# Two-layer post-norm kernel on eight cores: VectorE, SP and GpSimd orders in the feed-forward stage, and another tail

**Trace summary.** How to read it: one execution, slowest core, us unless ns; L and a number is a source line. 1 busy time by engine, 2 the same in 40 slices (tenths; PEclk the granted TensorE clock), 3 DMA queues, 4 the chain that set the end, 5 groups by cost and what they waited for, 6 DMA issues and landing times.

```text
span 360.6 us, 6460 instructions; the slowest of 8 cores (358.7 to 360.6 us)
## 1 busy us (share of the span) xinstructions
PE 344.5 (96%) x2167; PEld 283.5 (79%) x2167; DVE 272.5 (76%) x470; ACT 226.7 (63%) x462; POOL 174.1 (48%) x280
## 2 busy tenths in 40 slices
PE   7999999999999999999999999999999998978993
PEld 5787888887677888888677898988888878867983
DVE  3768655555889888986799999999999657464645
ACT  4867566557566565654977685584884865746641
POOL 2037744444336657657663285484572763205222
PEclk9999999999999999999999999999999998999999
DMA  6995001112102131137405152423424413233011
GB/s 180 309 324 179 31 32 30 31 29 60 58 3 58 61 87 31 41 81 175 145 1 103 47 114 62 96 80 93 96 57 119 105 57 75 58 97 67 31 54 63
DMA packets 54947, 30.84 MB, mean 86 GB/s; under 512 B 35585, under 2 KB 44417, under 8 KB 54914
## 3 DMA queue, kind: packets, MB, share of 16 engines
q1 hardware_dynamic: 54914, 30.43, 31.5%
HBM read 22.03 MB, written 8.39 MB: 84 GB/s over the span
## 4 chain that ended last, share of the span: by engine, by line
PE 47%; DVE 26%; issue 7%; DMA 5%; POOL 5%; ACT 4%; SPq 4%; DVEq 0%; POOLq 0%; ACTq 0%
PE psum_k L404 5%; DVE area L1086 4%; PE psum_k L407 4%; PE psum_k L406 4%; PE psum_q L404 4%; PE psum_q L406 4%; PE psum_q L407 4%; PE psum_v L404 4%; PE psum_v L406 3%; PE psum_v L407 3%; DVE stats L1054 3%; DVE q_prod L1018 3%; PE psum_o L404 2%; DVE area_r L1098 2%; DMA y_mid<-y_blocks 2%
## 5 line engine op out<-in xcount | busy, mean ns | idle before, releaser
L1273 POOL TENSOR_TENSOR area<-area 128x256 f32<-128x256 f32 x32 | 24.1, 774 | 50.1 <-DVE area L988 50.1
L1330 POOL TENSOR_SCALAR var_eps<-mean_var 128x1 f32<-128x1 f32 x32 | 10.8, 337 | 75.9 <-DVE mean_var L1056 73.5
L404 PE MATMUL psum_q<-wa_hi,key_hi 128*128 128x256 f32 x128 | 37.4, 292 | 5.2 <-DVE wa_lo L1093 5.2
L772 ACT ACTIVATE wa_hi<-area 128x512 fp32r<-128x512 f32 x32 | 19.6, 626 | 29.3 <-DVE area L1086 29.3
L404 PE MATMUL psum_v<-wa_hi,area_r 128*128 128x512 f32 (+1 forms) x92 | 36.9, 401 | 0.0
L406 PE MATMUL psum_q<-wa_lo,key_hi 128*128 128x256 f32 x128 | 36.8, 287 | 0.0
L407 PE MATMUL psum_q<-wa_hi,key_lo 128*128 128x256 f32 x128 | 36.7, 287 | 0.0
L406 PE MATMUL psum_v<-wa_lo,area_r 128*128 128x512 f32 (+1 forms) x92 | 35.5, 386 | 0.0
L407 PE MATMUL psum_v<-wa_hi,area_r 128*128 128x512 f32 (+1 forms) x92 | 35.4, 385 | 0.0
L404 PEld LDWEIGHTS psum_q<-wa_hi,key_hi 128*128 128x128 f32 x128 | 25.1, 196 | 6.5 <-issue 6.5
L1273 POOL TENSOR_TENSOR q_ring<-area 128x256 f32<-128x256 f32 x32 | 23.9, 767 | 13.0 <-DVE area L988 13.0
(11 more groups left out here) (184 smaller groups left out, 1046.6 us busy)
## 6 DMA issues: line engine op xcount, KB each, us to landing
area<-x_T SPq DMA_DIRECT2D x16, 256.0 KB, 2.7
x_res<-x SPq DMA_DIRECT2D x16, 256.0 KB, 3.2
y_mid<-y_blocks SPq DMA_DIRECT2D x64, 64.0 KB
area<-y_mid SPq DMA_DIRECT2D x64, 64.0 KB, 2.8
out<-area SPq DMA_DIRECT2D x15, 256.0 KB, 2.7
y<-w_kqv SPq DMA_DIRECT2D x8, 256.0 KB, 6.6
y<-w_ffn SPq DMA_DIRECT2D x6, 256.0 KB, 8.5
q_ring<-w_kqv SPq DMA_DIRECT2D x4, 256.0 KB, 8.3
```

What stands on the lines that cost most here:

```text
L404: nc.tensor.matmul(psum, lhs_hi(c), rhs_hi(c), start=(c == 0 and not onto), stop=False, skip_group_check=onto)
L772: nc.scalar.activation(hi[:, c:c + 2], mix[:, c:c + 2], ACT.Copy).then_inc(a_m, 1)
L1273: last = nc.gpsimd.tensor_tensor(parts[0][:, :, side], parts[1][:, :, side], parts[2][:, :, 1 - side], ALU.add)
L1330: nc.gpsimd.tensor_scalar(var_eps[:, place, n:n + 1], mean_var[:, place, n, 1:2], LN_EPS, None, ALU.add).then_inc(eps_added, 1)
```

**Old kernel.**

| | us |
|---|---|
| three runs | 364.35, 364.81, 362.31; median 364.35 |
| the profiled execution | 362.73 |
| its span, by core 0 to 7 | 359.4, 360.6, 359.8, 359.9, 358.7, 360.2, 358.7, 360.3 |
| its granted TensorE clock, mean by core | 0.996, 0.995, 0.987, 0.991, 0.995, 0.991, 0.997, 0.986 |

**Task.**

```
# attention layer, 16 heads of 32, linear in the sequence
q, k, v = split(x @ Wqkv.T + bqkv)
q, k    = relu(rope(rmsnorm(q) * gq)), relu(rope(rmsnorm(k) * gk))
attn    = (sum_l [v_l, 1] k_l) q -> numerator / (denominator + 1e-6)
x       = layernorm(x + rmsnorm(attn @ Wout.T + bout) * gout)      # y below
# feed-forward layer
y_prev  = y shifted by one token, 0 ahead of each sequence
xr, xk  = mu_r * y + (1 - mu_r) * y_prev,  mu_k * y + (1 - mu_k) * y_prev
out     = layernorm(y + sigmoid(xr @ W_r.T) * (square(relu(xk @ W_k.T)) @ W_v.T))
```

**Change tried.** Five edits, all in slots 16 to 32. (1) VectorE, second slots: the four key mixes of the next block come first, then `h_stats` and `q_scale`, `mixed_low`, `y_transpose`, `gated`, the receptance mixes. In first slots without attention (26, and after it there is no tile left) `y_transpose` stands between the two `key_low`. (2) SP: each tile of y is fetched in the slot in which it leaves, behind its own `y_leave` and ahead of the store of z. (3) GpSimd: the output RMS (`o_rms`) of the next tile goes ahead of the statistics of y in first slots; for blocks 5 to 7 the receptance halves are split in the second slot of the block before. (4) ScalarE: in first slots `z_write` always stands between the two `key_act`, with attention too. (5) Tail: VectorE adds epsilon and subtracts the mean in both halves, GpSimd only takes the power, then ScalarE scales the first half and stores it from its own queue while VectorE scales the second, which SP stores.

The core of the diff (declarations of semaphores and the moved `store_z` left out):

```diff
@@ SP, slot s
-                b, second = mix_slot(s)
-                if s == MIX_START or (second and 0 <= b < BLOCKS - 2):
+                if s == MIX_START:
                     for t in range(BT):
-                        y_return(BT * (b + 1 + second) + t)
+                        y_return(BT + t)
+                if s == MIX_START + 1:
+                    y_return(2 * BT)
                 t = within(s - MIX_START - 1, TILES)
+                if s > MIX_START and within(s - Y_LAG, TILES) is not None:
+                    y_return(s - Y_LAG)
                 if t is not None and t < LAST:
...
-            for h, cols in enumerate(HALVES):
-                sp.wait_ge(d_zo, h + 1)
-                sp.dma_start(out[LAST * P:, cols], z_out[:, LAST % 2, cols]).then_inc(stored[LAST % 2], 16)
+            sp.wait_ge(d_zo, 1)
+            sp.dma_start(out[LAST * P:, HALVES[1]], z_out[:, LAST % 2, HALVES[1]]).then_inc(stored[LAST % 2], 16)
@@ ScalarE, first slot
-                    if n is None:
-                        key_act(b, 0)
-                        z_write(BT * b - 2)
-                        key_act(b, 1)
-                    else:
-                        z_write(BT * b - 2)
-                        key_act(b, 0)
-                        key_act(b, 1)
+                    key_act(b, 0)
+                    z_write(BT * b - 2)
+                    key_act(b, 1)
+                    if n is not None:
                         o_squares(n)
@@ ScalarE, after the loop
+            act.wait_ge(stored[LAST % 2], 16 * (LAST // 2))
+            act.wait_ge(d_zc, 1)
+            act.wait_ge(p_zi, LAST + 1)
+            nc.scalar.activation(z_out[:, LAST % 2, HALVES[0]], z[:, LAST % 2, HALVES[0]], ACT.Copy,
+                                 scale=inv_std[:, 1, LAST:LAST + 1]).then_inc(a_zl, 1)
+            act.wait_ge(a_zl, 1)
+            act.dma_start(out[LAST * P:, HALVES[0]], z_out[:, LAST % 2, HALVES[0]]).then_inc(stored[LAST % 2], 16)
@@ VectorE, last_stats
+                dve.wait_ge(d_zm, LAST + 1)
+                nc.vector.tensor_scalar(var_eps[:, 1, LAST:LAST + 1], mean_var[:, 1, LAST, 1:2], LN_EPS, None,
+                                        ALU.add).then_inc(d_ve, 1)
+                for cols in HALVES:
+                    half_z = z[:, LAST % 2, cols]
+                    nc.vector.tensor_scalar(half_z, half_z, mean_var[:, 1, LAST, 0:1], None, ALU.subtract) \
+                        .then_inc(d_zc, 1)
@@ VectorE, last_write
-                for cols in HALVES:
-                    nc.vector.tensor_scalar(z_out[:, LAST % 2, cols], z[:, LAST % 2, cols], mean_var[:, 1, LAST, 0:1],
-                                            inv_std[:, 1, LAST:LAST + 1], ALU.subtract, ALU.mult).then_inc(d_zo, 1)
+                dve.wait_ge(d_zc, 2)
+                nc.vector.tensor_scalar(z_out[:, LAST % 2, HALVES[1]], z[:, LAST % 2, HALVES[1]],
+                                        inv_std[:, 1, LAST:LAST + 1], None, ALU.mult).then_inc(d_zo, 1)
@@ VectorE, first slot
                     key_low(b, 0)
                     if m is not None:
                         h_stats(m)
+                    if n is None and s - Y_LAG < TILES:
+                        y_transpose(s - Y_LAG)
                     key_low(b, 1)
...
-                    if s - Y_LAG < TILES:
+                    if n is not None:
                         y_transpose(s - Y_LAG)
@@ VectorE, second slot
+                    if b + 1 < BLOCKS and not key_mix_ahead(b + 1):
+                        for i in range(KC):
+                            mixed(b + 1, i)
                     if m is not None:
                         h_stats(m)
                     if n is not None and n + 1 < TILES:
                         q_scale(n + 1)
-                    if s - Y_LAG < TILES:
-                        y_transpose(s - Y_LAG)
-                    if b + 1 < BLOCKS and not key_mix_ahead(b + 1):
-                        mixed(b + 1, 0)
-                        mixed(b + 1, 1)
-                    if n is not None:
-                        gated(BT * b)
-                    if b + 1 < BLOCKS and not key_mix_ahead(b + 1):
-                        mixed(b + 1, 2)
-                        mixed(b + 1, 3)
                     if b + 1 < BLOCKS:
                         mixed_low(b + 1, 0)
                         mixed_low(b + 1, 1)
-                    if n is None:
-                        gated(BT * b)
+                    if s - Y_LAG < TILES:
+                        y_transpose(s - Y_LAG)
+                    gated(BT * b)
                     if b + 1 < BLOCKS:
                         for i in range(KC, 2 * KC):
                             mixed(b + 1, i)
@@ GpSimd
-                    inverse_std(1, LAST, d_zm, p_zv, p_zi)
+                    pool.wait_ge(d_ve, 1)
+                    nc.gpsimd.tensor_tensor(inv_std[:, 1, LAST:LAST + 1], var_eps[:, 1, LAST:LAST + 1], half[:, 1:2],
+                                            ALU.pow).then_inc(p_zi, 1)
                 elif not second:
-                    mixed_low(b, 0)
-                    mixed_low(b, 1)
+                    if not key_mix_ahead(b):
+                        mixed_low(b, 0)
+                        mixed_low(b, 1)
...
+                    if tail_tile(s + 1) is not None:
+                        o_rms(tail_tile(s + 1))
                     if m is not None:
                         inverse_std(0, m, d_mv, p_ve, p_is)
                         mean_shift(0, m, p_is, p_sh)
-                    if tail_tile(s + 1) is not None:
-                        o_rms(tail_tile(s + 1))
...
+                    if key_mix_ahead(b + 1):
+                        mixed_low(b + 1, 0)
+                        mixed_low(b + 1, 1)
                     if tail_tile(s + 1) is not None:
                         o_rms(tail_tile(s + 1))
                     inverse_std(1, BT * b, d_zm, p_zv, p_zi)
```

More of the change, by code:

```diff
@@ L223, in postnorm_layer @@
         ones_set, consts_set, t_begun = sem("ones_set"), sem("consts_set"), sem("t_begun")
+        d_ve, d_zc, a_zl = (sem(n) for n in ("d_ve", "d_zc", "a_zl"))
         row_in, zeros_set, a_row, d_row = (sem(n) for n in ("row_in", "zeros_set", "a_row", "d_row"))
@@ L314, in y_leave, with store_z @@
                     sp.dma_start(y_mid[t, :, j], y_blocks[:, j]).then_inc(y_out, 16)
+            def store_z(t):
+                sp.wait_ge(a_zo, t + 1)
+                sp.dma_start(out[t * P:(t + 1) * P, :], z_out[:, t % 2, :]).then_inc(stored[t % 2], 16)
             def y_return(t):
```

5 lines of the change are left out of this document (2 added, 3 removed).

**Forecast.** TensorE, busy 96% of the span, was taken as the bound, so only its gaps, half clock and tail could be won. Terms 5.7 + 0.3 = 6.0 us gave 356.7 to 358.3, forecast 357.6, range 354.4 to 361.6.

**Outcome.** The kernel now needs 1.2% less time.

The changed kernel takes 359.64 us (median of 4 runs, 359.20 to 359.95) against 363.95 us for the kernel before in the same rounds: a ratio of 0.988, with an interval from 0.985 to 0.991. It is faster by 1.2%. The forecast was 357.6 us in a range from 354.4 to 361.6, so the time lies in the range, 2.0 us above the forecast, and just outside the forecast's own range (356 to 359.2).

What follows compares the result with a forecast made beforehand.

Steps and rivals of the forecast that it cites:

- Blocks 1 to 4: Slots 18 to 24: VectorE nearly full, so reordering only moves TensorE's wait; 0, between 1 us lost and 2 won.
- `o_rms` first on GpSimd: GpSimd's RMS ahead of the statistics: worth 0, as VectorE's o_norm is queued behind a full VectorE.
- Slot 25: Split ahead of y_transpose(13): key product 5 starts 2.7 us sooner, plus 1.4 on core 1 without the clock drop.
- Block 6: Key product 6 starts at 314.8 after a gap of 1.6 (was 2.61), with 0.6 more inside it.
- SP's edit as a loss: Tile 13 sent behind tile 12's return and a store leaves at 300.7, not 298.4: 2.3 us lost, included in the sum.
- Receptance of tile 12: GpSimd's splits directly behind ScalarE's halves remove the 1.47 us wait, with 1.0 to spare.
- Block 7's key product: Starts at 332.2 instead of 337.93, 5.7 us won; tile 15's chain ends at 331.3, just covered.
- GpSimd's late statistics: Statistics of z up to 2.5 us late, delaying key_act(b, 1); claimed hidden by both receptance products (5.5 us).
- The tail: Last tile's scaling split over two engines, both stores issued together at about 358.0: 0.35 us won.
- the blocked power: Tail: GpSimd's power waits for VectorE's subtractions over a shared port; adds 0.7 to the time, chance 1 in 4.
- A's dearer queue: Rival: each landing and return on SP's queue before block 6 takes 0.75 longer, gap 3.1; 361.2 us, chance 0.22.
- C's late residual: Rival: SP, waiting every slot, issues residual loads late and holds h_stats in eight slots; 368 us, chance 0.06.

Runs made afterwards that it cites:

- dve_alone: Kernel before with only VectorE's changed order (mixes and splits ahead of transposition and gating), without the tail: ratio 0.987 to the kernel before.
- sp_pairs: Changed kernel with SP's order of before, both tiles of a block fetched as a pair: ratio 0.987 to the kernel before.
- z_behind: Changed kernel with ScalarE's z_write behind both key_act in block 7 alone: ratio 0.985 to the kernel before.
- pairs_tail_old: Changed kernel with SP's paired fetches, z_write behind both key_act in blocks 5 to 7, and the old tail: ratio 0.985 to the kernel before.
- pairs_z_late: Changed kernel with SP's paired fetches and z_write behind both key_act in blocks 5 to 7: 358.20 us, ratio 0.981 to the kernel before.
- orms_back: Changed kernel with GpSimd's o_rms behind the statistics of y again: ratio 0.988 to the kernel before.
- before_again: Kernel before, unedited, run again on the chip of the experiments: ratio 0.999.

**Why the prediction came out as it did.**

**Blocks 1 to 4: the term was 0, and 1.16 us were won.** The step that failed is "an order that lets the key product start sooner only moves TensorE's wait to the next result of VectorE". VectorE's pace is a bound, as dve_alone shows (23.5 us a block against TensorE's 23.0), and on two of its cores the wait does move to `q_low`, the result named, by 0.4 us. What the step left out is the lead: splits that end 2.35 instead of 1.19 us ahead of key product 1 last for all four blocks at a loss of 0.5 a block. The bound also took the idle time of VectorE as all that can be had, while 0.4 us a block of its busy time was q_prod held by GpSimd's add. With it "`o_rms` first on GpSimd: 0, as VectorE's `o_norm` is queued behind a full VectorE" failed as a mechanism, as o_norm did wait for it (a tenth of a us) and the add behind it came later; as a term it is 0 for the time, because the RMS alone leaves the landing wait on some cores. The bound of 2 us held it.

**Slot 25: right.** Key product 5 starts without a gap, 19.46 us behind key product 4 on all cores; the prediction had 19.3 (296.4 less 277.12). No core shows the fall of the clock that came with the gap before.

**Block 6: right in its mechanism, the gap smaller.** Foretold were a gap of 1.6 and 0.6 inside the key product. The second half's 0.6 is there on six cores (6.37 for 48 matmuls, not 5.75); the gap is between 0 and 1.5 on the eight cores. SP does what was worked out, one tile at a time with the landing waited out. Timeline of SP's queue on core 5, as the earlier trace rows:

```profile
291.55 2.33 SPq L315 DMA_DIRECT2D y_mid<-y_blocks  x4
296.41 2.53 SPq L333 DMA_DIRECT2D area<-y_mid  x4
298.98 0.60 SPq L319 DMA_DIRECT2D out<-area  x1
299.64 2.33 SPq L315 DMA_DIRECT2D y_mid<-y_blocks  x4
305.22 2.52 SPq L333 DMA_DIRECT2D area<-y_mid  x4
```

Tile 13 leaves 2.4 us behind the start of key product 5, not 4.3, because y_transpose(12) has moved: it starts at 288.93 on core 1, where it was at 291.60. That is the sign by which the forecast said that it would be wrong. Blocks 1 to 4 are behind it once more: key product 4 starts 1.4 sooner on this core, and VectorE, which is ahead of TensorE now, transposes 13.2 behind that start and not 14.5. The longer landings then took most of it (3.25 behind the last issue, not 2.95, and 3.15 for the return, not 1.8 to 2.55).

**SP's edit as a loss: right, and partly hidden.** The prediction put 2.3 us on it, and set the rule of the Trainium skill (DMA: Bandwidth & Descriptors, Rules for kernel authors: issue early, wait late) against the change. By the runs on cores 4 to 7 it costs 1.3 us in the changed kernel, and between 1.45 (traces) and 3.0 (spans) once z_write no longer stands in the same place. The rule agrees with the trace. But "without it the gap ahead of block 6 would be gone" is true of that gap alone: key product 7 still waits 0.6 in sp_pairs.

**Receptance of tile 12: right.** Its wait of 1.47 is gone on all cores.

**Block 7's key product: the sum near, the parts not.** 35.8 us were foretold from key product 5 to 7; the median is 35.39, but core 1, for which the sum was made, takes 34.20. And "just covered" is wrong: the chain of tile 15 leaves 0.5 to 1.5 us of gap on every core, and 0.6 inside the key product, which the smaller gap of block 6 makes up for.

**GpSimd's late statistics: the step that cost most.** "Its result is needed only after both receptance products (5.5 us), which hides it" holds for the value products of blocks 5 and 6. In block 7 TensorE puts only one receptance product ahead of the value product. The timeline of GpSimd, ScalarE and VectorE on core 5: the splits, the last of the statistics, z_write, and key_low(7, 1), which the value product waits for at 344.39.

```profile
336.32 3.06 POOL L1381 TENSOR_TENSOR wa_lo<-area,wa_hi 128x512 fp32r<-128x512 f32 x2 [6.04 <-ACT wa_hi L779]
340.76 0.27 POOL L1352 TENSOR_SCALAR shift<-mean_var,inv_std 128x1 f32<-128x1 f32 x1
...
341.06 0.82 ACT L799 ACTIVATE area<-area,shift,inv_std 128x512 f32<-128x512 f32 x1 [2.36 <-POOL shift L1352]
...
343.65 0.69 DVE L1108 TENSOR_TENSOR area_r<-area,area_r 128x512 fp32r<-128x512 f32 x1 [3.72 <-ACT area L790]
```

The value product takes 3.77 instead of 2.72, and VectorE comes 0.8 late to the last tile: 1.9 us, which z_behind won back (1.07 of the matmuls and 0.81 of the tail). The cover was read off blocks 5 and 6 and carried over to a block that has half of it.

**The tail: 0.35 forecast, 0 to 0.2 measured.** The power was not held up by the two subtractions beside it; it took 0.58, as before, so that the blocked power, a chance of 1 in 4, did not come. All of the tail on core 5, from the last aggregation on, as the earlier trace rows:

```profile
353.83 0.21 DVE L1140 BATCH_NORM_AGGREGATE mean_var<-stats 128x2 f32<-128x12 f32 x1
354.15 0.60 DVE L1146 TENSOR_SCALAR area<-area,mean_var 128x256 f32<-128x256 f32 x2
354.31 0.58 POOL L1427 TENSOR_TENSOR inv_std<-var_eps,half 128x1 f32<-128x1 f32 x1 [1.98 <-DVE var_eps L1142]
355.01 0.51 ACT L958 ACTIVATE area<-area,inv_std 128x256 f32<-128x256 f32 x1 [1.83 <-POOL inv_std L1427]
355.03 0.35 DVE L1154 TENSOR_SCALAR area<-area,inv_std 128x256 f32<-128x256 f32 x1 [0.28 <-POOL inv_std L1427]
355.41 0.33 SPq L393 DMA_DIRECT2D out<-area  x1
355.55 0.38 ACTq L961 DMA_DIRECT2D out<-area  x1
```

The scaling still starts 1.2 us behind the start of the last aggregation (355.03 less 353.83), as it did in pairs_tail_old (350.59 less 349.39). VectorE is done with the subtractions when the power ends, and waits 0.28 for it, so that taking the epsilon and the mean off GpSimd's and the scaling's hands wins nothing; what is won is the two engines side by side. From the start of that aggregation to the end it takes 4.30 to 4.37 us on cores 4 to 7 of this trace, as in the kernel before (4.29 to 4.39), and 4.12 to 4.15 on cores 0 to 3; in pairs_z_late 4.13 to 4.25. The step that failed is "now both go at about 358.0", which takes the time from issue to end as the same for both queues: the last store goes 0.3 sooner from ScalarE's queue but takes 0.1 to 0.3 longer to the end.

**The sum.** For core 1 the forecast was a span of 354.6; core 1 has 354.4. That agreement is luck: its key product 7 starts 2.8 us sooner than foretold (329.4 against 332.2, of which 1.2 were won in blocks 1 to 4 and 1.6 in blocks 5 and 6), and what follows takes 2.6 longer than foretold (25.0 against 22.4). For the slowest core, 5, the span is 3.5 above it: it starts key product 1 1.9 later (208.82 against 206.91), wins 1.0 more up to key product 5 (88.45 against 89.49), is level up to key product 7 (35.73 against 35.8), and loses 2.7 behind it (25.1 against 22.4). "The spans should come together" is wrong: they are 3.7 us apart, where it was 1.9, and 2.4 of that is there at key product 1. The measured time has the same luck in it: the 1.16 us that were put at 0 make up for part of the 1.9 us of the late statistics, and without them it would be near 360.8 (an estimate, 359.64 plus 1.16). Of the rivals, A's dearer queue is there in part (the return of tile 13 takes 0.6 to 1.35 longer, its landing 0.3), but the gap stayed under 1.5; C's late residual did not come.

**What to carry to other kernels.**

When a late instruction is said to be hidden, count the cover in the last block by that block's own program: the drain has fewer products, and what is free in every block before is paid there. Where an engine looks full, ask how long each of its instructions takes at its shortest in the same trace; the difference is time that an order can win. An engine that is a little too slow for the loop can still be kept off the critical path for a few blocks, if the order gives it a lead: hold the lead against the loss per block and the number of blocks. An edit that removes one wait shows its whole worth only when the next wait in the same place is gone too, as SP's order did here beside a moved z_write.

**What the runs showed of the hardware that was not expected.**

A VectorE product of two SBUF tensors (128x512, 0.68 us alone) took 1.83 us when a GpSimd add of the same size began just before it; the add took 1.30 us whether q_prod began 0.02 or 0.43 behind it. In other pairs, where the add also began 0.01 us ahead (21 of 24 in orms_back, 3 of 24 in before_again), it was the add that was held, 1.84 us, and q_prod took 0.68. The four DMAs that take one tile to `y_mid` landed 2.53 us behind their last issue for one tile and 3.25 for the next, and SP's longest wait for them was 3.9. The last store on ScalarE's queue was issued 1.72 us behind the start of the last aggregation, and the span ended 2.4 to 2.65 later by core; on SP's queue with the old tail it was issued at 2.02, and the end came 2.3 later (pairs_tail_old). Why core 5 began its products 2 us late in the first trace of the changed kernel stays open.
